# Row counts summed from signs of the transposed tiles, ranks scattered by column, five sorted packs under the layers

## The edit

Counts: ScalarE takes the sign of each transposed tile as it lands, in bf16; GpSimd adds tiles 0 to 8, VectorE tiles 9 to 15, and TensorE sums over partitions, once into columns and once broadcast over all partitions. The loads of 15 row tiles, whose signs ScalarE counted before, are gone. Ranks: ScalarE does 9 columns of 128 rows and VectorE 6, each over all 1920 keys from SBUF, and GpSimd scatters each column as soon as its rank is there. Layer 1 no longer waits for the ranks. Packs 1 (before layer 1's norms), 2, 3, 4 (before layer 2's) and 5 (after them) run ahead of layer 3; before, packs 1 and 2 stood before layer 2's norms and pack 3 after them. The bf16 parts of the densely done rows are cast at other places in ScalarE's order. The diff, cut to its core (declarations, semaphores and some small buffers left out):

```diff
 WIDTH = [min(GW, SLOTS[t] - q * GW) for t in range(T) for q in range(GROUPS[t])]
 FIRST = [sum(WIDTH[:g]) for g in range(NGROUPS)]
-FIRST_LATE = 4
-KEYS_AFTER = 5
+FIRST_LATE = 6
+RA = 9
+SP0, SP1 = 9, 10
 NS = T - 1
-KW = [HW, NS * P - HW]
+RANKED = [k for i in range(RA) for k in ((RA + i, i) if RA + i < NS else (i,))]
 QV0 = 12
 Q_OF = [QV0] + list(range(QV0)) + list(range(QV0 + 1, T))
 T_OF = [Q_OF.index(q) for q in range(T)]
         parts0 = sb("parts0", [P, QG, N], BF16)
         acc_rows = parts0[:, 0:2, :].rearrange("p q n -> p (q n)").bitcast(F32)
         signs = sb("signs", [P, N], BF16)
+        key_bc = pack_in[:, 0, :]
+        row_ids = pack_in[:, 1, :].bitcast(I32)
         X = sb("X", [P, T, D])
         U = sb("U", [P, T, D])
...
         SV = pool[:, 14 * N + P * H:14 * N + P * H + D]
         X0R = 14 * N + P * H + D
         sxu = pool[:, X0R:X0R + XR * 3 * D].rearrange("p (r e) -> p r e", r=XR)
-        rank_junk = hid[:, :, :, :].rearrange("p a t d -> p (a t d)")
+        rank_junk = hid[:, :, :, :].rearrange("p a t d -> p (a t d)").bitcast(BF16)
+        sign_in = [pack_in[:, 0, :].bitcast(BF16)[:, 0:N], XT2.bitcast(BF16)[:, 0:N], XT2.bitcast(BF16)[:, N:2 * N]]
+        signs1 = pack_in[:, 0, :].bitcast(BF16)[:, N:2 * N]
         f_xs = edge[:, 0:4, :, :].rearrange("p r s d -> p (r s d)")
...
                 sp.dma_start(adjT_sb[:, J, :], adjT[J * P:(J + 1) * P, :]).then_inc(s_adjT[J], 16)
                 if J == 0:
                     sp.dma_start(X[:, TC:, :], xr[:, TC:, :]).then_inc(s_x, 16)
-            for t in range(1, T):
-                if t >= 3:
-                    sp.wait_ge(s_plus, t - 2)
-                sp.dma_start(pack_in[:, t % 2, :], adjS[t * P:(t + 1) * P, :]).then_inc(s_nat[t % 2], 16)
-            sp.wait_ge(s_plus, T - 2)
-            sp.dma_start(pack_in[:, 0, 0:N // QV], adjV).then_inc(s_vin, 16)
+            sp.wait_ge(s_kb, H)
+            sp.dma_start(pack_in[:, 1, 0:N // QV], adjV).then_inc(s_vin, 16)
             sp.wait_ge(s_order, 16 * NS)
...
             for m, v in ((ident, 0.0), (sel_f, 0.0)):
                 pl.memset(m[:, :], v).then_inc(s_pchain, 1)
             pl.iota(seg_i, pattern=[[SEGW, MAXS], [0, 8]], base=JBASE, channel_multiplier=0).then_inc(s_pchain, 1)
+            pl.iota(row_ids, pattern=[[-1, N]], base=N - 1, channel_multiplier=0).then_inc(s_const, 1)
...
             pl.sem_inc(s_const, 1)
+            for J in range(1, SP0):
+                pl.wait_ge(s_sg, J + 1)
+                if J > 1:
+                    pl.wait_ge(s_sgp, J - 1)
+                pl.tensor_tensor(signs[:, :], signs[:, :], sign_in[(J - 1) % 3], ALU.add).then_inc(s_sgp, 1)
             pl.wait_ge(s_adjT[T - 1], 16)
             def take_rows(k):
                 q, h = divmod(k, H)
                 return bass.IndirectOffsetOnAxis(ap=col, axis=0)
             def load_rows(t):
-                if t == 1:
-                    pl.wait_ge(s_plus, T - 1)
-                elif t == 2:
-                    pl.wait_ge(s_plus, T)
-                    pl.wait_ge(s_pfree, 1)
-                else:
+                if t > 1:
                     pl.wait_ge(s_pfree, t - 1)
-                pl.indirect_dma_start(pack_in[:, t % 2, :], None, adjS, by_row(perm[:, t - 1:t])).then_inc(s_pin[t % 2], 16)
+                b = (t + 1) % 2
+                pl.indirect_dma_start(pack_in[:, b, :], None, adjS, by_row(perm[:, t - 1:t])).then_inc(s_pin[b], 16)
...
             for k in range(2):
                 take_rows(k)
-            pl.wait_ge(s_rank, 1)
-            for k in range(NS):
+            for n, k in enumerate(RANKED):
+                pl.wait_ge(s_rank, n + 1)
                 pl.indirect_dma_start(order, by_row(rank_i[:, k:k + 1]), ids[:, k, :], None).then_inc(s_order, 16)
+            pl.wait_ge(s_pld, 16)
+            pl.tensor_scalar(perm[:, :], ids[:, :, 0], 0.0, float(N - 1), ALU.max, ALU.min).then_inc(s_perm, 1)
             pl.wait_ge(s_perm, 1)
-            for t in range(1, 3):
-                load_rows(t)
-            for k in range(2, QG * H):
-                take_rows(k)
-            for t in range(3, 5):
-                load_rows(t)
+            load_rows(1)
+            load_rows(2)
+            take_rows(2)
+            load_rows(3)
+            take_rows(3)
+            load_rows(4)
+            load_rows(5)
...
                 act.dma_start(rows[:, k, :], r).then_inc(s_w, 16)
             act.dma_start(msgb_col[:, :], msg_b.rearrange("a d -> d a")).then_inc(s_w, 16)
-            counted = [0]
-            def count_signs(t):
-                if t:
-                    act.wait_ge(s_nat[t % 2], 16 * ((t + 1) // 2))
+            ring = 0
+            for J in range(T):
+                act.wait_ge(s_adjT[J], 16)
+                if J == 0:
+                    dst = signs[:, :]
+                elif J == SP0:
+                    dst = signs1
                 else:
-                    act.wait_ge(s_vin, 16)
-                w = N if t else N // QV
-                if counted[0]:
-                    act.wait_ge(s_plus, counted[0])
-                counted[0] += 1
-                act.activation(signs[:, 0:w], pack_in[:, t % 2, 0:w], ACT.Sign, accum_out=plus[:, t:t + 1]).then_inc(s_plus, 1)
+                    dst = sign_in[ring % 3]
+                    if ring >= SP0 + 2:
+                        act.wait_ge(s_sgd, ring - SP0 - 1)
+                    elif ring >= 3:
+                        act.wait_ge(s_sgp, ring - 2)
+                    ring += 1
+                act.activation(dst, adjT_sb[:, J, :], ACT.Sign).then_inc(s_sg, 1)
             act.wait_ge(s_const, NCONST)
...
                 act.activation(Dn[:, c * TC:(c + 1) * TC, :].rearrange("p t d -> p (t d)"), ps[2][:, :], ACT.Copy).then_inc(s_Dnc, 1)
             copy_Y(0, 0)
-            count_signs(1)
             copy_Y(0, 1)
-            count_signs(2)
-            count_signs(3)
             act.wait_ge(s_rs, 1)
-            act.activation(row_sum[:, :], psS[1][:, 0:T], ACT.Copy).then_inc(s_rowsum, 1)
+            act.activation(row_sum[:, :], psS[0][:, 0:T], ACT.Copy).then_inc(s_rowsum, 1)
             act.wait_ge(s_rowsum, 1)
             act.activation(dis_root[:, :], row_sum[:, :], ACT.Sqrt, bias=eps_deg[:, :]).then_inc(s_dis, 1)
             roots(0)
-            count_signs(4)
+            cast_part(0, 0)
             copy_Y(0, 2)
-            count_signs(5)
+            cast_part(0, 1)
             roots(1)
-            count_signs(6)
+            cast_part(0, 2)
             copy_Y(0, 3)
-            count_signs(7)
+            cast_part(1, 0)
             roots(2)
-            count_signs(8)
-            count_signs(9)
+            cast_part(1, 1)
             roots(3)
-            for t in range(10, T):
-                count_signs(t)
-            count_signs(0)
-            for k in range(2):
-                cast_parts(k)
-            act.wait_ge(s_kb, 1)
-            for k in range(NS):
-                if k >= 2:
-                    act.wait_ge(s_arank, k - 1)
-                o = k % 2 * HW
-                act.activation(signs[:, o:o + KW[1]], psB[1][:, 0:KW[1]], ACT.Sign, bias=keycol[:, k:k + 1], scale=-1.0,
-                               accum_out=above[:, 1, k:k + 1]).then_inc(s_arank, 1)
+            act.wait_ge(s_kb, H)
+            for k in range(RA):
+                if k:
+                    act.wait_ge(s_arank, k)
+                act.activation(signs[:, 0:NS * P], key_bc[:, P:N], ACT.Sign, bias=keycol[:, k:k + 1], scale=-1.0,
+                               accum_out=above[:, k:k + 1]).then_inc(s_arank, 1)
+                if k == 0:
+                    cast_part(1, 2)
+            for i in range(3):
+                cast_part(2, i)
             copy_Y(1, 0)
             for c in range(NC):
...
                 ins.then_inc(s_packed, 1)
                 dve.wait_ge(s_packed, t + 1)
+            def add_signs(J):
+                dve.wait_ge(s_sg, J + 1)
+                if J > SP1:
+                    dve.wait_ge(s_sgd, J - SP1)
+                nc.vector.tensor_tensor(signs1, signs1, sign_in[(J - 2) % 3], ALU.add).then_inc(s_sgd, 1)
             dve.wait_ge(s_adjT[0], 16)
             for J in range(1, T):
                 dve.wait_ge(s_adjT[J], 16)
                 ins = nc.vector.tensor_tensor(acc_rows, adjT_sb[:, 0, :] if J == 1 else acc_rows, adjT_sb[:, J, :], ALU.add)
                 if J < T - 1:
                     link(ins)
+                if J - 2 >= SP1:
+                    add_signs(J - 2)
             ins.then_inc(s_accall, 1)
+            for J in range(T - 2, T):
+                add_signs(J)
+            dve.wait_ge(s_sgp, SP0 - 1)
+            dve.wait_ge(s_sgd, T - SP1)
+            nc.vector.tensor_tensor(signs[:, :], signs[:, :], signs1, ALU.add).then_inc(s_sgadd, 1)
             dve.wait_ge(s_x0, 16)
             dve.wait_ge(s_x, 16)
...
```

(121 more changed lines are left out.)

## The computation

```python
x = LN(x + relu(adj @ (x @ K) + b))                              # layer 0
x = LN(x + (D (adj + I) D) @ (x @ W)),  D = rsqrt(rowsum(adj))   # layer 1
x = LN(x + x @ Wself + (adj @ x / max(rowsum, 1)) @ Wneigh)      # layer 2
m_ij = gelu(x_i @ Ms.T + x_j @ Md.T + msg_b)                     # layer 3
agg_i = sum_j adj_ij * m_ij
h = gelu([x, agg] @ upd_w.T + upd_b) + x
x = LN(x + LN(h) * ln_w + ln_b)
```

## Baseline

| | before |
|---|---|
| time, median of 3 runs | 670.77 us (669.35 to 671.75) |
| the profiled execution's own time | 670.57 us |
| its span | 668.7 us |
| mean granted TensorE clock | 0.822 of full |
| busy: VectorE (DVE) | 480.0 us, 72% |
| busy: TensorE (PE) | 425.3 us, 64% |
| busy: ScalarE (ACT) | 352.2 us, 53% |
| busy: GpSimd (POOL) | 348.3 us, 52% |
| HBM traffic | 72.94 MB read, 5.37 MB written |

### One profiled run, no edit

One profiled execution on the slowest core, in us unless ns is written; L12 is line 12 of the kernel. 1 busy time (PEld: TensorE's weight loads), 2 busy tenths in 40 slices (PEclk: granted clock), 3 DMA queues, 4 the chain that ended last, 5 costly groups with the idle time before them and its releaser, 6 DMA issues.

```text
span 668.7 us, 6309 instructions
## 1 busy us (share of the span) xinstructions
PE 425.3 (64%) x1555; PEld 241.1 (36%) x1570; DVE 480.0 (72%) x1534; ACT 352.2 (53%) x629; POOL 348.3 (52%) x394
## 2 busy tenths in 40 slices
PE   6999995979999979955544636336065434345340
PEld 2445444446445564523332413224032213223230
DVE  2882533947598465687649698989888999899842
ACT  0006565381032126967864939558295665668660
POOL 4001001407242006777777777777777777777721
PEclk9998896999999969986775858697586777588975
DMA  9996684100513013551163233133233333222200
GB/s 341 411 417 223 242 298 173 32 1 6 166 31 126 5 49 116 148 151 52 51 44 126 56 114 118 51 120 118 63 106 119 117 120 90 92 56 71 56 21 17
DMA packets 30081, 78.82 MB, mean 118 GB/s; under 512 B 8501, under 2 KB 18346, under 8 KB 24154
## 3 DMA queue, kind: packets, MB, share of 16 engines
q0 software_dynamic: 13264, 39.14, 20.5%
q1 hardware_dynamic: 15472, 38.73, 15.6%
q10 hardware_dynamic: 1306, 0.53, 0.3%
HBM read 72.94 MB, written 5.37 MB: 117 GB/s over the span
## 4 chain that ended last, share of the span: by engine, by line
POOL 21%; DVE 21%; ACT 19%; PE 16%; issue 15%; DMA 7%; SPq 0%; POOLq 0%; DVEq 0%; ACTq 0%
POOL adjT_sb L494 14%; PE ps L1020 12%; ACT adjT_sb L665 6%; DVE cpos L799 5%; DVE adjT_sb L931 4%; DVE cand L796 4%; ACT adjT_sb L688 4%; DMA pack_in<-in_adjS 4%; PE psB L1020 3%; POOL rows_by_rank L456 2%; DMA xs<-in_adj 2%; ACT signs L605 2%; ACT signs L535 2%; ACT adjT_sb L671 1%; POOL xs L423 1%
## 5 line engine op out<-in xcount | busy, mean ns | idle before, releaser
L494 POOL DMA_INDIRECT adjT_sb<-msg_dst_rows,jslot x263 | 256.9, 977 | 127.0 <-issue 78.6
L1020 PE MATMUL psB<-parts,sel_bf 128*128 128x512 bf16 x241 | 91.6, 472 | 164.2 <-DVE adjT_sb L931 160.8
L665 ACT ACTIVATE adjT_sb<-adjT_sb 128x1024 f32<-128x1024 f32 x128 | 141.4, 1140 | 67.9 <-DVE adjT_sb L931 67.9
L931 DVE SCALAR_TENSOR_TENSOR adjT_sb<-adjT_sb,psB 128x1024 f32<-128x1024 f32 x128 | 151.1, 1218 | 27.4 <-ACT adjT_sb L665 27.0
L1020 PE MATMUL ps<-adjT_sb,X 128*128 128x512 f32 x256 | 116.4, 612 | 6.7 <-DMA adjT_sb<-in_adjT 6.7
L1020 PE MATMUL ps<-adjT_sb 128*128 128x128 f32 (+1 forms) x526 | 88.9, 323 | 30.5 <-ACT adjT_sb L671 30.5
L1020 PEld LDWEIGHTS ps<-adjT_sb 128*128 128x128 f32 x526 | 88.0, 239 | 47.1 <-issue 34.0
L1020 PEld LDWEIGHTS psB<-parts,sel_bf 128*128 128x128 bf16 x256 | 17.5, 104 | 214.2 <-DVE adjT_sb L931 210.4
L688 ACT ACTIVATE adjT_sb<-ident,wslot 128x128 f32<-128x128 f32 x233 | 74.1, 387 | 0.0
L1020 PEld LDWEIGHTS ps<-adjT_sb,X 128*128 128x128 f32 x256 | 49.5, 197 | 64.9 <-issue 64.9
L944 DVE TENSOR_TENSOR adjT_sb<-adjT_sb 128x512 f32<-128x512 f32 (+3 forms) x72 | 46.1, 643 | 33.4 <-DMA adjT_sb<-msg_dst_rows,jslot 29.5
(11 more groups left out here) (138 smaller groups left out, 525.7 us busy)
## 6 DMA issues: line engine op xcount, KB each, us to landing
adjT_sb<-in_adjT SPq DMA_DIRECT2D x16, 1024.0 KB, 8.1
pack_in<-in_adjS SPq DMA_DIRECT2D x15, 1024.0 KB, 4.8
adjT_sb<-msg_dst_rows,jslot POOLq DMA_INDIRECT x263, 2.5
xs<-in_adj POOLq DMA_DIRECT2D x16, 128.0 KB, 3.6
node_rows<-adjT_sb SPq DMA_DIRECT2D x4, 512.0 KB, 3.3
msg_dst_rows<-adjT_sb SPq DMA_DIRECT2D x16, 64.0 KB
node_rows<-X SPq DMA_DIRECT2D x4, 256.0 KB, 3.6
X<-in_x SPq DMA_DIRECT2D x1, 768.0 KB, 7.4
```

The source lines that it names most:

```text
L494: pl.indirect_dma_start(edge[:, g % RING, k, :], None, table, by_row(jslot[:, FIRST[g] + k:FIRST[g] + k + 1])).then_inc(s_gath[g % RING], 16)
L665: act.activation(gel[:, h, :], dT[:, h * HW:(h + 1) * HW], ACT.Gelu, bias=sT[:, bass.ds(col, 1)] if not isinstance(col, int) else sT[:, co ...
L931: nc.vector.scalar_tensor_tensor(out=junk[:, h, :], in0=gel[:, h, :], scalar=1.0, in1=psB[h][:, :], op0=ALU.mult, op1=ALU.mult, accum_out= ...
L1020: return nc.tensor.matmul(out_, l, r, start=start, stop=stop)
```

## A guess before measuring

It took GpSimd's gathers to bound the tile-message stage, so the table's store time counts: row order 55 us earlier leaves 10 to 11, with the row load and shorter tail 13, giving 657 us, range 646 to 667.

## Timing with the edit

Run time went up by 2.1%.

| | before | after |
|---|---|---|
| time, median | 670.06 us (4 runs) | 684.52 us (4 runs, 682.15 to 685.43) |
| the profiled execution's own time / span | 670.57 / 668.7 us | 685.43 / 683.6 us |
| layer 1's first product on TensorE starts | 82.2 us | 114.1 us |
| row order (`perm`) there | 171.4 us | 153.7 us |
| first gather of layer 3 | 252.95 us | 276.8 us |

The changed kernel is slower: 1.0214 of the time before, 95% interval 1.0171 to 1.0257. The last rows of the table place the loss. Layer 3 starts 23.85 us later; from its first gather to its last it takes 5.0 us less (376.6 against 381.6), and what follows 3.9 us less (30.2 against 34.1). 23.85 - 8.9 is the 14.9 us by which the span grew.

The account below looks back on a forecast made before the run.

Parts of the forecast that it names:

- eight adds of 2048: GpSimd's sign adds before layer 0's norms: 34 us at 2.12 us for 1024 columns, last tile's signs at about 59 us.
- some 5 to 7 us later: End of layer 0, claimed to come 5 to 7 us later than before because of the sign adds.
- The way to a slower kernel that the prediction named: GpSimd's bf16 add taking 8.5 us: signs end near 90, layer 1 starts 30 us later than reckoned, some 688 us; slower 0.10.
- done near 110: Rank columns on ScalarE (9) and VectorE (6), scattered as they come: done near 110 us, perm near 117 instead of 171.4.
- 10 to 11: Gain in us left before layer 3, of a row order 55 us earlier, after packs moved forward and TensorE's own work.
- 2 to 3: Gain in us from layer 3 and its tail: one row load fewer, 1.3 us, and a slightly shorter tail.
- freed of the rank wait: TensorE in layer 1 no longer waiting for ranks, its aggregate for layer 2 ready about 10 us earlier.
- VectorE's path behind the row order: From perm near 117 us through pack 1, layer 1's norms and packs 2 to 4 to layer 2's norms from 198.

## Review

### Why the prediction was wrong

The forecast was 657 us, 13 faster; it took 684.52, 14.5 slower than the 670.06 of before.

**The main cause: two engines' adds hold each other up.** The signs of the tiles are added on GpSimd while VectorE adds the same tiles up for the row sums. Alone, GpSimd's bf16 add of 2048 columns takes 4.06 us and VectorE's f32 add 2.29 us; side by side they take 5.9 and 6.0 us, so each pair takes nearly the sum, 6.35 us. VectorE's seven adds that should have taken 16 us took 41.98, its adds end at 87.3 us, and layer 0's norms start there instead of at 58.2. With thirteen of VectorE's fifteen row-sum adds left out the kernel took 667.3 us; with all sign adds moved to VectorE, nothing left out, 667.4 us, where its 30 adds were done at 67.9 us. Either way some 17 us come back, more than the whole loss. ScalarE's reading of the same tiles is not the reason, because it reads them in the second of these kernels too, and VectorE's f32 add took 2.29 us there.

The Trainium skill, "SBUF — State Buffer", section "Who interferes with whom", states that a VectorE instruction with two inputs in SBUF contends with a GpSimd instruction that reads SBUF, and that the pair of ports that the two share is an exclusive lock. The traces agree: 6.0 us for a pair of adds that take 4.06 and 2.29 us alone. The order of the first adds agrees too: VectorE's add at 23.37 us, begun 0.5 us before GpSimd's first, took its usual 2.29 us, GpSimd's ended 3.9 us after it (29.58), and VectorE's next 2.2 us after that (31.75).

**The step that failed.** The prediction priced "eight adds of 2048" at 34 us from a subtraction that GpSimd had done without such an add on VectorE beside it, had layer 0 end "some 5 to 7 us later", and went on from there. The price alone was right (33.3 us for the eight with VectorE's row-sum adds left out, and 47.2 in the changed kernel), and so was the start, 23.9 us. What failed is the overlap: whether both streams run at full speed at once was never asked. Layer 0's norms began 29.1 us later than before (87.3 against 58.2) and layer 1's first product 31.9 us later. The "5 to 7 us" was too small even without the collision: with all signs on VectorE the norms began at 68.7 us, 10.5 later than before, with ScalarE's first copy of layer 0 behind its last sign, at 63.8 us instead of 55.2.

The way to a slower kernel that the prediction named, a GpSimd add of twice the price and some 688 us, came out nearly in size by luck: signs summed at 87.3 us against "near 90", 684.5 us. Its reason was wrong: GpSimd's bf16 add of 2048 columns took 4.06 us alone, its f32 subtraction of 1024 columns 2.12, so bf16 is no dearer per column.

**A second cost was overlooked.** The densely done rows are split into bf16 parts, with subtractions on GpSimd and casts on ScalarE, and the new order puts that into layer 0's norms. VectorE's scalings there take 2.5 to 3.0 us instead of 0.9 to 1.1 beside a subtraction, and a root waits behind a cast. The prediction had ranks "done near 110" and the row order at 117, 29 us behind layer 1's first product (82.2 us before, and 6 more); it came 39.6 us behind (114.1 to 153.65). With the signs on VectorE and the split of 32 rows left out as well the kernel took 659.4 us, ratio 0.9847, against 667.4 with the signs on VectorE alone, and the row order came 32.7 us behind (92.5 to 125.2). That kernel does less work (loads, casts and subtractions of those rows are all gone, so what each costs is open), and that its time is close to the forecast of 657 is in part luck: its first gather of layer 3 came only 3.4 us earlier than in the kernel before, where the prediction had 10 to 11, and layer 3 with what follows gave 7.5 us, where it had 2 to 3.

**One freed wait came back.** The prediction had TensorE "freed of the rank wait" in layer 1. TensorE waited 11.3 us there, until 174.2 us, because ScalarE's copy of layer 1's first aggregate stands behind casts of densely done rows that GpSimd loads only after the row order (153.65 us). VectorE's pack 1 ended at 177.6 us and held layer 1's norms as long, so this wait is not the main loss; its own price was not measured.

**What held.** VectorE's path behind the row order: from there to layer 2's norms it took 80.3 us (153.65 to 233.97), 81 forecast. Pack 1 took 17.5 us (18 forecast), layer 1's norms 19.3 (20), packs 2 to 4 37.1 (36.9), and TensorE came to layer 2's first project at 231.6 us, 2.4 before VectorE was ready for it. Layer 3 stayed bound by GpSimd's gathers: 263 of them at 967 ns with 0.3 us of issue after each, and no wait over 0.3 us for a free buffer or a row load from the first to the last. It and its tail gave 8.9 us against 2 to 3 forecast: 3.9 in the tail, where VectorE ended its work on the slots 3.1 us behind the last gather instead of 6.4 (that two packs less in this stage are the reason was not tested); 2.4 for the row loads, ten instead of eleven and without a wait of 0.8; and 2.6 for gathers that took 10 ns less each, and that mean lay anywhere from 965 to 977 ns in these runs.

**The wait that the profile shows is not the price.** TensorE's 26.6 us behind ScalarE's copy looks like ScalarE's order. With the first two copies moved between the signs that wait fell to 5.9 us, but TensorE then waited 12.3 us for VectorE's row sums, the norms still began at 86.9 us, and the kernel took 680.3 us.

### What to carry to other kernels

Before work goes to GpSimd to relieve VectorE, look at what VectorE does in that very stretch: price the pair as a sum, not as the longer of the two, and take the price of one from a row that had the other beside it. Here this held for adds of two tensors from SBUF, and VectorE's short scalings of one tensor were held up beside a GpSimd subtraction too. Try the engine that is faster at it even if it is busier: fifteen bf16 adds cost VectorE 18 us, and the kernel was 17 us faster than with eight of them on GpSimd. And when a long wait points at one engine's order, check which engine would have ended next.

### What the runs showed of the hardware that was not expected

- Two streams of adds, one on GpSimd (4.06 us alone) and one on VectorE (2.29 us alone), fall into step: seven of VectorE's adds in 42 us with GpSimd's between them, 6.0 for a pair, 0.35 less than the sum. The records show both engines busy all the time, so the busy share tells nothing; only the mean of one instruction, against the same one elsewhere, gives it away.
- Four scalings of 128 columns on VectorE, one SBUF tensor in each, took 2.98 us beside a GpSimd subtraction and 1.12 us without. The Trainium skill, "SBUF — State Buffer", section "Who interferes with whom", counts `tensor_scalar` among the operations that can contend.
- After the wait of 26.6 us TensorE ran its next eight products in 2.08 us instead of 1.16: the granted clock was 0.50 of full from 82 to 86.5 us, the lower of its two levels, where the kernel before had 1.00 for the same products. From 56 to 120 us it was 0.65 on average in this kernel and 0.84 in the one before. With the signs on VectorE and the split of the densely done rows left out TensorE came back just as slowly from a wait of 8.8 us (0.50 from 64.5 to 70 us), and layer 0's norms took 8.7 us less all the same.
